# Differential-attention layers: the value projection, the last values product, and who makes the normalised rows

## What was changed

TensorE does the value projection after slot 59 (was 61) and the last values product after slot 62 (was 59). VectorE turns the fourth part of `o_ps` after slot 63 (was 60), and inverts it in slot 0 of the next item; GpSimd's combining and squaring of it move to the start of its next item; VectorE's turn back and sum of squares go from slots 3 and 6 to 5 and 8, and ScalarE's scaling of the turned rows from slot 8 to 10. GpSimd no longer makes the normalised rows `xn` with four operations of (x - mean) * rstd; it makes a shift, -mean * rstd, and ScalarE makes `xn` as x * rstd + shift in four activations, two after the exponentials of slot 35 and two after those of slot 37. TensorE's turn of `xn` stays at slot 39. A repeated host-side filling of one weight array is left out of the diff below.

```diff
--- before.py
+++ after.py
@@ -50,7 +50,7 @@
 EXTRA = (6, 12, 20, 26, 34, 40, 48, 54)
 DOWN_SLOTS = (3, 6, 9, 12)
 UP_SLOTS = (43, 47, 50, 53)
-QUAD_TURNS = (17, 31, 45, 60)
+QUAD_TURNS = (17, 31, 45, 63)
 SCALE = float(F) ** -0.5
 RMS_EPS = 1.1920929e-07
 LN_EPS = 1e-05
@@ -127,6 +127,8 @@
         mv = sb("mv", [P, QT, 2])
         rstd = sb("rstd", [P, QT])
         xn = sb("xn", [P, QT, D])
+        nmean = sb("nmean", [P, QT])
+        shift = sb("shift", [P, QT])
         oT = sb("oT", [P, TOK])
         hT = sb("hT", [P, TOK])
         u_in = sb("u_in", [P, HT, TOK])
@@ -371,7 +373,7 @@
                 last.then_inc(wo_ready, 1)
 
             def turn_h(itt, free, value):
-                pe.wait_ge(xn_done, QT * (itt + 1))
+                pe.wait_ge(xn_done, itt + 1)
                 pe.wait_ge(free, count(value))
                 for a in range(QT):
                     last = tr(work3[:, a, :], xn[:, a, :], ident[:])
@@ -414,9 +416,9 @@
                 if n in UP_SLOTS and tail:
                     j = UP_SLOTS.index(n)
                     up(it - 1, w, j, u_in_done if j else ht_done, HT * (it - 1) + j if j else it)
-                if n == 59:
+                if n == 62:
                     weigh_values(it, par, STEPS - 1)
-                if n == 61 and projections:
+                if n == 59 and projections:
                     values(it + 2, u_in_done if tail else k_out, HT * it if tail else it + 3)
 
             def item(it, par):
@@ -490,6 +492,16 @@
                 act.wait_ge(wo_ready, itt)
                 A(oT[:], o_back[:], ACT.Copy, scale=w[:, RW0:RW0 + 1]).then_inc(ot_done, 1)
 
+            def norm_x(itt, tiles):
+                if tiles[0] == 0:
+                    act.wait_ge(rs_done, 2 * (itt + 1))
+                    act.wait_ge(x1_done, itt + 1)
+                    act.wait_ge(ht_ready, itt)
+                for a in tiles:
+                    last = A(xn[:, a, :], x1[:, a, :], ACT.Identity, bias=shift[:, a:a + 1], scale=rstd[:, a:a + 1])
+                if tiles[-1] == QT - 1:
+                    last.then_inc(xn_done, 1)
+
             def affine_h(itt, w):
                 act.wait_ge(ht_ready, itt + 1)
                 A(hT[:], work_ps[:], ACT.Identity, scale=w[:, G0:G0 + 1], bias=w[:, B0:B0 + 1]).then_inc(ht_done, 1)
@@ -512,7 +524,7 @@
                     exps(it, m)
                     if m == 0 and maxima and tail:
                         keep_values(it + 1, 1 - par)
-                    if m == issued(8) - 1 and tail:
+                    if m == issued(10) - 1 and tail:
                         scale_o(it - 1, w)
                     if m == issued(27) - 1 and projections:
                         copy_x(it + 2)
@@ -520,6 +532,10 @@
                         keep_projection(it + 2, 0)
                     if m == issued(34) - 1 and projections:
                         keep_projection(it + 2, 1)
+                    if m == issued(35) - 1 and tail:
+                        norm_x(it - 1, (0, 1))
+                    if m == issued(37) - 1 and tail:
+                        norm_x(it - 1, (2, 3))
                     if m == issued(40) - 1 and tail:
                         affine_h(it - 1, w)
                     for j, n in enumerate(UP_SLOTS):
@@ -537,6 +553,7 @@
                 item(it, it % 2)
             last = ITEMS - 1
             scale_o(last, wt[1])
+            norm_x(last, (0, 1, 2, 3))
             affine_h(last, wt[1])
             for j in range(HT):
                 hidden(last, wt[1], j)
@@ -594,7 +611,7 @@
                     dve.wait_ge(rms_done, itt + 1)
                     dve.wait_ge(xb_done, itt + 1)
                     dve.wait_ge(x1b_done, itt)
-                    dve.wait_ge(xn_done, QT * itt)
+                    dve.wait_ge(xn_done, itt)
                 for a in tiles:
                     last = V.scalar_tensor_tensor(out=x1[:, a, :], in0=work3[:, a, :], scalar=rms[:, a:a + 1],
                                                   in1=xb[:, a, :], op0=ALU.mult, op1=ALU.add)
@@ -631,9 +648,11 @@
                         turn_maxima(it, 1)
                     if n == DOWN_SLOTS[-1] + 1 and tail_end:
                         add_mlp(it - 2)
-                    if n == 3 and tail:
+                    if n == 0 and tail:
+                        invert(it - 1, QUADS - 1)
+                    if n == 5 and tail:
                         turn_back(it - 1)
-                    if n == 6 and tail:
+                    if n == 8 and tail:
                         sum_squares(it - 1)
                     if n == 16 and tail:
                         mean_squares(it - 1)
@@ -671,6 +690,7 @@
                 item(it, it % 2)
             last = ITEMS - 1
             add_mlp(last - 1)
+            invert(last, QUADS - 1)
             turn_back(last)
             sum_squares(last)
             mean_squares(last)
@@ -782,20 +802,20 @@
                 pool.nop(nofuse=True)
                 G.tensor_scalar(rms[:], rms[:], omd[:], None, ALU.mult).then_inc(rms_done, 1)
 
-            def norm_x(itt):
+            def root_x(itt):
+
                 pool.wait_ge(mv_done, itt + 1)
                 pool.nop(nofuse=True)
+                pool.wait_ge(xn_done, itt)
+                pool.nop(nofuse=True)
                 G.tensor_scalar(rstd[:], mv[:, :, 1], LN_EPS, None, ALU.add).then_inc(ve_done, 1)
-                pool.wait_ge(ve_done, itt + 1)
+                G.tensor_scalar(nmean[:], mv[:, :, 0], -1.0, None, ALU.mult).then_inc(ve_done, 1)
+                pool.wait_ge(ve_done, 2 * (itt + 1))
                 pool.nop(nofuse=True)
                 G.tensor_tensor(rstd[:], rstd[:], half[:], ALU.pow).then_inc(rs_done, 1)
-                pool.wait_ge(rs_done, itt + 1)
-                pool.nop(nofuse=True)
-                pool.wait_ge(ht_ready, itt)
-                pool.nop(nofuse=True)
-                for a in range(QT):
-                    G.tensor_scalar(xn[:, a, :], x1[:, a, :], mv[:, a, 0:1], rstd[:, a:a + 1],
-                                    ALU.subtract, ALU.mult).then_inc(xn_done, 1)
+                pool.wait_ge(rs_done, 2 * itt + 1)
+                pool.nop(nofuse=True)
+                G.tensor_tensor(shift[:], nmean[:], rstd[:], ALU.mult).then_inc(rs_done, 1)
 
             def add_bias(itt, w):
                 pool.wait_ge(x1_done, itt + 1)
@@ -808,13 +828,16 @@
             def item(it, par):
                 tail, tail_end, maxima, projections = runs(it)
                 w = wt[1 - par]
+                if tail:
+                    combine(it - 1, 3)
+                    square(it - 1)
                 split_maxima(it, 1)
                 if tail:
                     root_mean(it - 1)
                 constants(it, wt[par])
                 combine(it, 0)
                 if tail:
-                    norm_x(it - 1)
+                    root_x(it - 1)
                 combine(it, 1)
                 if maxima:
                     split_maxima(it + 1, 0)
@@ -825,8 +848,6 @@
                 if tail:
                     add_bias(it - 1, w)
                 combine(it, 2)
-                combine(it, 3)
-                square(it)
 
             G.memset(half[:], -0.5).then_inc(half_ready, 1)
             pool.wait_ge(half_ready, 1)
@@ -841,8 +862,10 @@
             for it in range(ITEMS):
                 item(it, it % 2)
             last = ITEMS - 1
+            combine(last, 3)
+            square(last)
             root_mean(last)
-            norm_x(last)
+            root_x(last)
             add_bias(last, wt[1])
 VOCAB = 8000
 TAPS = 3
```

More of the change, by code:

```diff
@@ L1982, in lay_out @@
     a["gate_out"] = a["gate_out"].reshape(OPS3 * GE // 4, -1)
+    a["gate_out"] = np.zeros((OPS3 * GE // 4, 4, 2, VW), f32)
+    for c in range(4):
+        for e in range(OPS3 * GE // 4):
+            unit = c * (OPS3 * GE // 4) + e
+            for half in range(2):
+                a["gate_out"][e, c, half, half * OPS3 + unit // GE] = w2[unit]
+    a["gate_out"] = a["gate_out"].reshape(OPS3 * GE // 4, -1)
     a["w_gate"] = np.stack([np.stack([w1[0], none, w1[1], none, w1[46], w1[44], w1[45], b1]),
```

## What the kernel has to compute

```
def layer(xc, p):
    wq, wk, wv, rw, wo, bob, dw, g1, bn1, w1, bb1, w2, bb2 = p
    B, S, D = xc.shape
    H = rw.shape[0]                      # 8 heads, two softmaxes each: 16 groups of width 8
    F = D // (2 * H)
    qs = (xc @ wq.T).reshape(B, S, H, 2, F)
    ks_ = (xc @ wk.T).reshape(B, S, H, 2, F)
    scores = jnp.einsum('bqhif,bkhif->ibhqk', qs, ks_) * F ** (-0.5)
    atts = jax.nn.softmax(scores, axis=-1)
    att = atts[0] - dw * atts[1]
    vs = (xc @ wv.T).reshape(B, S, H, D // H)
    o = jnp.einsum('bhqk,bkhe->bqhe', att, vs)
    o = o / jnp.sqrt(jnp.mean(o * o, axis=(-2, -1), keepdims=True) + RMS_EPS) * rw
    xa = (o.reshape(B, S, D) @ wo.T + bob) * (1.0 - dw)
    xc = xa + xc
    h = _layernorm(xc, g1, bn1)
    h = jax.nn.gelu(h @ w1.T + bb1, approximate=False)
    xc = h @ w2.T + bb2 + xc
    return (xc, None)
```

## Where the time went without the edit

| | before |
|---|---|
| measured, median of 3 | 4332.83 us |
| the profiled execution, own time | 4330.03 us |
| its span | 4328.2 us |
| TensorE (PE) busy | 3909.7 us, 90% |
| VectorE (DVE) busy | 3524.5 us, 81% |
| ScalarE (ACT) busy | 3195.5 us, 74% |
| GpSimd (POOL) busy | 1948.3 us, 45% |
| one item, from one gelu's table load (2024.34 us) to the next (2078.91 us) | 54.57 us |

### One profiled run, no edit

The page is one execution under the profiler, slowest core; times in us unless marked ns, Lnnn a source line. Parts: engine busy times, 40 slices in busy tenths (PEclk is TensorE's granted clock), DMA queues, the critical chain, the costliest instruction groups (busy, mean ns, idle before and its releaser), DMA issues. The chain is left out here.

```text
span 4328.2 us, 77721 instructions
## 1 busy us (share of the span) xinstructions
PE 3909.7 (90%) x23698; PEld 1348.1 (31%) x23698; DVE 3524.5 (81%) x7437; ACT 3195.5 (74%) x5796; POOL 1948.3 (45%) x3036
## 2 busy tenths in 40 slices
PE   4888869999999999999999999999999999999944
PEld 2333322333333333333333333333333333333323
DVE  3677749888888888888888888888888888888739
ACT  1666735777787877878778787878778787787744
POOL 7667322444444444444444444444444444444336
PEclk6878968999999999999999999999999999999965
DMA  4333212323323332222222332223233222232112
GB/s 121 90 90 92 68 60 85 93 93 93 93 93 93 93 93 93 93 93 93 93 93 93 93 93 93 93 93 93 93 93 93 93 93 93 93 93 93 55 57 69
DMA packets 393303, 386.59 MB, mean 89 GB/s; under 512 B 109431, under 2 KB 346527, under 8 KB 391175
## 3 DMA queue, kind: packets, MB, share of 16 engines
q1 hardware_dynamic: 386743, 369.03, 27.4%
q0 software_dynamic: 6144, 12.60, 1.1%
HBM read 234.80 MB, written 146.53 MB: 88 GB/s over the span
## 5 line engine op out<-in xcount | busy, mean ns | idle before, releaser
L557 DVE TENSOR_REDUCE mx<-s_ps 128x1 f32<-128x512 f32 x4096 | 2613.8, 679 | 470.6 <-PE s_ps L317 461.8
L467 ACT ACTIVATE probs<-st_ps 128x512 f32<-128x512 f32 x4096 | 2203.1, 602 | 728.5 <-PE st_ps L305 718.9
L317 PE MATMUL s_ps<-k_ops,q_ops 48*128 48x512 bf16 x4096 | 1305.0, 393 | 68.8 <-DVE mx L557 61.3
L305 PE MATMUL st_ps<-q_ops,k_ops 51*128 51x512 bf16 x4096 | 1227.6, 392 | 60.9 <-ACT probs L467 60.7
L329 PE MATMUL o_ps<-probs,v_ops 128*32 128x512 f32 x8192 | 1114.3, 617 | 1.0 <-ACT probs L467 1.0
L305 PEld LDWEIGHTS st_ps<-q_ops,k_ops 51*128 51x128 bf16 x4096 | 276.7, 95 | 1265.2 <-ACT probs L467 1102.5
L317 PEld LDWEIGHTS s_ps<-k_ops,q_ops 48*128 48x128 bf16 x4096 | 305.5, 94 | 413.1 <-DVE mx L557 303.2
L780 POOL TENSOR_TENSOR rms<-sumsq,half 128x4 f32<-128x4 f32 x64 | 66.3, 1037 | 734.8 <-DVE sumsq L589 734.8
L392 PE MATMUL work_ps<-wt,u 128*128 128x128 f32 x2048 | 315.2, 301 | 4.9 <-ACT u L506 4.9
L392 PEld LDWEIGHTS work_ps<-wt,u 128*128 128x128 f32 x2048 | 263.6, 201 | 146.9 <-issue 139.6
L384 PE MATMUL work_ps<-hT,wt 128*128 128x512 f32 x512 | 290.0, 649 | 4.1 <-ACT u_in L501 2.8
(11 more groups left out here) (201 smaller groups left out, 4356.0 us busy)
## 6 DMA issues: line engine op xcount, KB each, us to landing
scr_q<-parts SPq DMA_DIRECT2D x384, 128.0 KB, 1.8
scr_k<-parts SPq DMA_DIRECT2D x384, 128.0 KB, 1.8
q_ops<-scr_q SPq DMA_DIRECT2D x512, 96.0 KB, 2.3
k_ops<-scr_k SPq DMA_DIRECT2D x512, 96.0 KB, 2.4
wt<-in_w_tail SPq DMA_DIRECT2D x64, 708.0 KB, 4.7
xs<-x_hist SPq DMA_DIRECT2D x64, 256.0 KB, 2.8
xt<-x_hist SPq DMA_DIRECT2D x64, 256.0 KB, 2.8
x_hist<-x SPq DMA_DIRECT2D x64, 256.0 KB, 2.1
```

What stands on the lines that cost most here:

```text
L305: mm(st_ps[t % 3][:], k_ops[par][rows, g // 2, kt * P:(kt + 1) * P], q_ops[par][rows, g // 2, :], start=True, stop=True).then_inc(st_ready, 1)
L317: mm(s_ps[t % 3][:], q_ops[par][rows, g // 2, qt * P:(qt + 1) * P], k_ops[par][rows, g // 2, :], start=True, stop=True).then_inc(s_ready, 1)
L467: A(probs[:, s % 4, n % 4, :], st_ps[t % 3][:], ACT.Exp, scale=SCALE).then_inc(exp_done, 1)
L557: V.reduce_max(mx[:, f, c:c + 1], s_ps[t % 3][:], AX.X).then_inc(s_taken, 1)
```

## Expected

The prediction took TensorE to set the time of the layers, losing mostly at the turn between items. It summed 4333 - 45 (rarer half-speed stretches) + 13 (ScalarE's pieces) = 4301, about 4300 us, range 4250 to 4360.

## Measured

New time over old: 1.0054, so slower.

The kernel after takes 4358.72 us (median of 13 runs, 4342.56 to 4365.51), against 4332.83 us before (median of 13 runs, 4325.33 to 4346.15); the ratio is 1.0054, 95% interval 1.0044 to 1.0065. It is slower by about 0.5%, where the prediction said 0.8% faster; the time is inside the stated range.

A forecast was written before the change was run, and what follows sets the result against it.

The forecast's parts named there:

- -45 + 13 us: Over the layers: 45 us back from rarer half-speed stretches, 13 us added on TensorE by ScalarE's new work.
- TensorE sets the time of the layers: In the layers, from 2500 to 3000 us, TensorE is busy 481.23 of 500 us; an item takes 54.57 us.
- Half-speed stretches become rarer and give back 45 us: At the turn between items: a shorter thin stretch makes falls to 1.2 GHz rarer; two thirds of 70 us return.
- thin stretch: Turn from one item to the next: VectorE busy without a break, TensorE only 0.56 us of one; expected to shorten.
- the 70 that the prediction worked out from the mean clock: Clock loss in the layers: mean clock 0.98 makes 1.1 us an item, about 70 us in 64 items.
- Idle time and three buffers take most of ScalarE's work: Slots 35 to 40: four pieces cost ScalarE 1.5 us an item; 0.2 us reaches TensorE, 13 us in all.
- GpSimd's relief is worth nothing: GpSimd's normalised rows: no engine waits for them in the list of waits, so removing that work gains nothing.
- The other way out that was named: Clock falls as often; ScalarE's pieces delay exponentials and slot 39's turn, 0.5 us an item, 32 us: 4365 us.
- Slower by over 0.2%: Whole kernel: outcome given 0.30, against 0.56 for faster by over 0.2% and 0.14 for within 0.2%.

## Looking back

### Why the prediction was wrong

The forecast was 4300 us, faster by 33 us; the kernel took 4358.72 us, slower by 0.54% (0.44 to 0.65). The main cause is the part of the change that hands the normalised rows to ScalarE: alone, with every slot back in its old place, it made the kernel take 4354.2 us, ratio 1.0058. An item (one sequence in one layer) is 64 slots. ScalarE makes its rows in four activations, the pieces, two and two, and the second pair stands behind the exponentials of slot 37. It ends 0.65 us after TensorE is ready for its turn (the transposition of the rows) at slot 39, and TensorE goes through its list in order, so it stands. The step from slot 39 to slot 40 grew from 1.09 to 1.82 us, and the undisturbed item (one without a stretch at granted clock 0.50) from 53.42 to 54.13 us: 62 x 0.71 = 44 us. Fewer stretches at half speed gave 24 us of it back in the two traced executions. So the forecast's -45 + 13 us was -24 + 44 us in the layers; the medians of the whole kernel differ by 26 us.

- **"TensorE sets the time of the layers": right.** VectorE's and GpSimd's shares fell or stayed, and each stop of TensorE showed in full in the item (0.71 us of item for 0.65 us of idle TensorE before the turn).
- **Half-speed stretches become rarer and give back 45 us, since work moves to the thin stretch, where TensorE has little to do: wrong in size, and for the most part in cause.** They did become rarer: of 62 items 39 were disturbed by one before and 26 after. What they cost beyond undisturbed items fell from 3357.1 - 62 x 53.42 = 45 us to 3377.7 - 62 x 54.13 = 21 us (the first two items, which are shorter, are in both; without them it is 52 and 28 us). So 24 us came back, not 45, and all that could have come back was some 50 us, not the 70 that the prediction worked out from the mean clock. (The 54.57 us that it gave for an item is that of a disturbed one.) The moved slots did part of this when they stood alone: the same cost was 31 us, and the kernel took 4320.5 us, ratio 0.9977 (0.9959 to 0.9995). But the rows alone, without any moved slot, brought it down to 21 us, and the moved slots added nothing to that. These costs are from one execution each. The thin stretch did not go: after slot 59 the undisturbed item takes 3.81 us against 3.79, VectorE is still busy without a break, and TensorE still works only 0.61 us of one.
- **Idle time and three buffers take most of ScalarE's work, 0.2 us an item is left, 13 us: wrong, and this turned the sign; it was 0.71 us an item, 44 us.** Two terms failed. The small error is the price of a piece, put at 0.38 us and measured at 0.486 us. Its fixed part was taken from an activation with one operand per row (687 ns for 512 columns), and a piece has two, scale and shift; an activation of 512 columns with two took 784 ns in the same kernel, 0.10 us more. The Trainium skill, page "ScalarE: Activation LUTs", section "What ACT_TABLE_LOAD costs", puts 186 ns + 0.833 ns a column on an activation and about 93 ns on each such operand. From these figures an estimate for 128 columns and two operands is 479 ns, and the trace agrees with 486. Neighbouring pieces overlap, so the four occupied 1.74 us, against 1.5 in the sum. The large error is the place. The idle time that was counted on (0.45 us) lies behind the exponential of slot 38, and the turn at slot 39 needs the result before it. A margin can't be read from the share of idle time: GpSimd's rows were ready 1.5 us ahead of the turn, ScalarE's too late.
- **"GpSimd's relief is worth nothing": nothing speaks against it.** It lost 166 us of busy time (1948.3 to 1782.5), but in the list of waits of the kernel before no engine had waited for its rows, so there was nothing to shorten. No run takes the relief alone.
- **The other way out that was named, 0.5 us an item and 4365 us, named the right mechanism**, delayed exponentials and a delayed turn. It missed that the longer item would also be disturbed less often, so that its 4365 us came close in part by luck: the item's loss was larger (0.71 us), and the clock gave 24 us back. Slower by over 0.2% was given 0.30 and should have been the likeliest case. The lateness could have been added up from the trace of the kernel before, in ScalarE's own order: in one item the four exponentials of slots 35 to 38 start at 1464.60 us and take 2.07 us, so the first three end at about 1466.2 us; with 1.5 us for the pieces that is 1467.7 us, an estimate, while TensorE began its turn at 1467.02 us.

The delay is ScalarE's and not the turn's alone. With the turn one slot later TensorE stopped 0.86 us for an exponential instead, and the kernel took 4362.0 us (item 54.50 us). With the pieces two slots earlier the wait of the turn was gone, 0.40 us an item were left (53.82 us), and the kernel took 4332.0 us, ratio 0.9997 (0.9979 to 1.0014), the same as before.

What decides which items are disturbed is open. In the traces of the six kernels the time at half speed in 62 items went down as the undisturbed item got longer (156 and 122 us at 53.4 us, 102 at 53.8, 95 and 84 at 54.1, 29 at 54.5), but each is one execution.

### What to carry to other kernels

When work moves to another engine, its time of delivery counts, not that engine's idle share: add up, in that engine's own order, what stands between the input's readiness and the reader's slot, and compare it with the time at which the reader arrives. Three buffers between an engine and TensorE do not hide a delay of that engine for long: here TensorE stood at the reader (0.65 us) or, with the reader one slot later, at the next tile that the three buffers had to take (0.86 us). Compare undisturbed periods and disturbed ones separately: a mean clock that rises can go with a time that rises.

### What the runs showed of the hardware

- The fall to half speed always came at the same place, 0.8 to 2.0 us after VectorE's first row maximum of an item (apart from one in each trace of five at 2.1 to 3.5 us), just behind the stretch in which TensorE has gaps, and lasted 3.4 us or twice that. One stretch of 3.4 us makes an item about 1.15 us longer (53.42 to 54.57, 54.13 to 55.3 us); one of 6.8 us, 2.7 us. The Trainium skill, page "TensorE: Matmul & The Clock Gate", section "What's actually happening", says that TensorE's clock is throttled by default and that activity releases it. The place of the falls agrees.
- In the kernel before, disturbed items follow each other, up to nine in a row at 54.57 us. In the kernel after they stand alone or nearly so, 55.3 us between items of 54.13 us. With the rows handed to ScalarE and no slot moved, a stop of 0.7 us in one place went with 24 us less lost to half speed, about half of the stop's own 44 us, in one execution against one of before.
- Undisturbed items behind the first two repeat to within 0.02 us in every trace (a single one of 54.09 us among those of 53.82 apart), so in a periodic kernel a difference of 0.4 us an item can be placed at its slot from two single executions, although the whole times scatter by 20 us.
